# Attention over values in two passes of 96 and 32 keys instead of one pass of 128

**Profile.** One profiled execution on the slowest core, in us unless ns is written; L12 is line 12 of the kernel. 1 busy time (PEld: TensorE's weight loads), 2 busy tenths in 40 slices (PEclk: granted clock), 3 DMA queues, 4 the chain that ended last, 5 costly groups with the idle time before them and its releaser, 6 DMA issues.

```text
span 220.2 us, 2854 instructions
## 1 busy us (share of the span) xinstructions
PE 168.9 (77%) x876; PEld 90.3 (41%) x876; DVE 153.9 (70%) x529; ACT 99.9 (45%) x239; POOL 83.1 (38%) x146
## 2 busy tenths in 40 slices
PE   0593879799999976984699499769849699889910
PEld 0441242343434633541468356434426456435400
DVE  2658997888662378688599657777597557477971
ACT  2445949783666323170352315233516208354631
POOL 2511424631335050204657675418021220064882
PEclk9999999997999995599669758965997859999985
DMA  5930000000000000000000000000000000000011
GB/s 161 323 111 1 0 3 1 0 3 0 0 0 6 0 0 0 0 3 0 0 0 0 1 1 0 3 0 0 0 0 3 0 1 0 0 3 0 0 48 48
DMA packets 3025, 3.98 MB, mean 18 GB/s; under 512 B 169, under 2 KB 2602, under 8 KB 2883
## 3 DMA queue, kind: packets, MB, share of 16 engines
q1 hardware_dynamic: 3011, 3.80, 5.7%
HBM read 3.28 MB, written 0.52 MB: 17 GB/s over the span
## 4 chain that ended last, share of the span: by engine, by line
PE 45%; DVE 31%; ACT 8%; POOL 8%; issue 4%; DMA 1%; POOLq 1%; ACTq 0%
PE PS L985 36%; PE PS L992 7%; DVE stats L660 3%; POOL rstd L363 3%; DVE even L693 2%; DVE odd L290 2%; PE PS L1035 2%; DVE hq L694 2%; DVE mv L663 2%; DVE ha L686 1%; DMA xbuf<-x_dram 1%; POOL hq L399 1%; ACT odd L444 1%; DVE mxx L912 1%; ACT xbuf L453 1%
## 5 line engine op out<-in xcount | busy, mean ns | idle before, releaser
L376 POOL TENSOR_SCALAR_AFFINE_SELECT PR<-PR 128x256 f32<-128x256 f32 x32 | 15.5, 489 | 31.6 <-ACT PR L511 31.4
L360 POOL TENSOR_SCALAR veps<-mv 128x4 f32<-128x4 f32 x14 | 3.2, 228 | 60.2 <-DVE mv L663 60.2
L985 PE MATMUL PS<-PR,odd 128*32 128x512 f32 (+3 forms) x128 | 24.4, 466 | 1.5 <-POOL PR L376 1.3
L511 ACT ACTIVATE PR<-PS 128x1024 f32<-128x1024 f32 (+3 forms) x32 | 21.6, 705 | 6.5 <-PE PS L985 6.5
L985 PE MATMUL PS<-identb 128*128 128x512 bf16 x63 | 18.9, 448 | 0.6 <-POOL rstd L363 0.4
L444 ACT ACTIVATE even<-PS 128x384 f32<-128x384 f32 (+4 forms) x24 | 11.5, 495 | 15.4 <-PE PS L992 14.2
L985 PE MATMUL PS<-we,xtbuf 128*128 128x512 f32 x32 | 16.4, 591 | 0.0
L985 PE MATMUL PS<-wguT,xtbuf 128*128 128x352 f32 x32 | 13.8, 593 | 1.7 <-ACT even L554 1.0
L363 POOL TENSOR_TENSOR rstd<-veps,mhalf 128x4 f32<-128x4 f32 x14 | 14.5, 1039 | 1.2
L992 PE MATMUL PS<-cst,even 128*90 128x128 f32 (+1 forms) x56 | 10.7, 333 | 4.9 <-ACT even L593 3.5
L992 PE MATMUL PS<-cst,xbuf 128*128 128x128 f32 x28 | 7.4, 356 | 7.9 <-DVE xbuf L681 6.7
(11 more groups left out here) (196 smaller groups left out, 393.6 us busy)
## 6 DMA issues: line engine op xcount, KB each, us to landing
wm<-wmid_dram SPq DMA_DIRECT2D x1, 1075.0 KB, 8.4
xbuf<-x_dram SPq DMA_DIRECT2D x2, 256.0 KB, 3.6
we<-wexp_dram SPq DMA_DIRECT2D x1, 512.0 KB, 10.8
out_dram<-hbuf SPq DMA_DIRECT2D x2, 256.0 KB, 2.3
wg<-wgu_dram SPq DMA_DIRECT2D x1, 352.0 KB
ebf<-ebias_dram SPq DMA_DIRECT2D x1, 260.0 KB
cst<-consts_dram SPq DMA_DIRECT2D x1, 217.5 KB, 3.2
wd<-wdn_dram SPq DMA_DIRECT2D x1, 176.0 KB, 9.9
```

Of the source, the lines that this page charges most:

```text
L376: nc.gpsimd.affine_select(out=p, in_=p, pattern=[[0, 2], [1, P]], compare_op=ALU.is_ge, fill=0.0, base=0, channel_multiplier=-1).then_inc( ...
L511: nc.scalar.activation(PR[:, n % SLOTS, :, 0:w], PS[:, 2 * (n % 2):2 * (n % 2) + 2, 0:w], ACT.Exp, scale=8.0).then_inc(exp_done, 1)
L985: return nc.tensor.matmul(out_, lhsT, rhs, start=start, stop=stop, skip_group_check=True)
```

**Starting point.**

| what | value |
|---|---|
| time, median of 3 runs | 219.42 us (218.54 to 221.6) |
| profiled execution, its own time | 221.94 us |
| its span | 220.2 us |
| mean granted TensorE clock | 0.866 |
| PE busy | 168.9 us (77%), 876 instructions |
| PE weight loads busy | 90.3 us (41%) |
| DVE busy | 153.9 us (70%) |
| ACT busy | 99.9 us (45%) |
| POOL busy | 83.1 us (38%) |
| chain that ended last, shares | PE 45%, DVE 31%, ACT 8%, POOL 8%, issue 4% |
| products of exponentials and values | 128 records, 24.4 us busy |

**Reference program.**

```python
qkv = xn @ w_qkv                       # xn = layernorm(x), 3 * 64 columns
q, k, v = map(to_heads, jnp.split(qkv, 3, axis=-1))
q, k = _l2norm(q), _l2norm(k)
sim = jnp.einsum('bhid,bhjd->bhij', q, k) * 8.0
sim = jnp.where(causal_mask, sim, jnp.finfo(sim.dtype).min)
attn = jax.nn.softmax(sim, axis=-1)
o = jnp.einsum('bhij,bhjd->bhid', attn, v)
o = o.transpose(0, 2, 1, 3).reshape(b, n, -1)
return o @ w_out
```

**Change tried.** Each product over 128 keys becomes two that add into the same PSUM strip: over keys 0 to 95 and over keys 96 to 127. The order within a unit is: head 0 over 96 keys, head 1 over 96, head 0 over 32, head 1 over 32. The other engines' instructions, the waits and the operands in memory stay.

```diff
@@ -1054,10 +1054,12 @@
                 pe.wait_ge(qkv_used[b], V_COPIED)
                 if b and j == 0:
                     pe.wait_ge(o_read[g][b - 1], 1)
-                for i in range(2):
-                    at = STRIP * (2 * pair + i)
-                    last = mm(PS[at:at + STRIP, 4 + g, j * P:S], Vpad[b][:, j, 4 * g + 2 * pair + i, :],
-                              PR[:, n % SLOTS, i, 0:S - j * P], start=(j == 0), stop=(j == T - 1))
+                for keys in (slice(0, 3 * STRIP), slice(3 * STRIP, P)):
+                    for i in range(2):
+                        at = STRIP * (2 * pair + i)
+                        last = mm(PS[at:at + STRIP, 4 + g, j * P:S], Vpad[b][keys, j, 4 * g + 2 * pair + i, :],
+                                  PR[keys, n % SLOTS, i, 0:S - j * P], start=(j == 0 and keys.start == 0),
+                                  stop=(j == T - 1 and keys.stop == P))
                 last.then_inc(pv_done, 1)
```

**Predicted.** TensorE was taken to set the pace from about 23 to 71 us. Of 21.6 us added, 6.9 from the first batch item and 10.3 from the second remained: 219.4 + 17.2 = 236.6, called 237 us, range 229 to 243.

**After the run.** The edit cost 11.4% of the run time.

The changed kernel took 250.9 us (median of four executions, 245.36 to 258.25), the kernel before 220.51 us beside it. The ratio is 1.1139, with a 95% interval from 1.0973 to 1.1305. It is taken over executions within 1.5% of the fastest, so it is smaller than the quotient of the two medians.

The account below looks back on a forecast made before the run.

Parts of the forecast that it names:

- the term for TensorE's clock: In the attention: clock already 0.86 of full speed from 45 to 57.5 us, so 236.6 us was raised to 237.
- more columns in a row: On TensorE in the attention: more columns in a row may keep the clock lowered for longer; 237 us said after 236.6.
- a second pass costs what the first does: Each split unit grows by 0.99, 0.78, 0.57 or 0.36 us for 512, 384, 256 or 128 columns; 21.6 us in all.
- a term that the forecast put at nothing: Within a split unit: keys do not count; 96 keys cost what 128 did, and 32 keys cost that again.
- idle time of TensorE: First item's 10.8 us use 1.84 + 2.03 us idle; some 0.5 us of the second's hide behind the next normalisation.
- 221 us by overlap: Rival in the split units: 32-key pass runs beside the 96-key one at 0.1 us a unit; 221 us, one in ten.
- The two heads of a pass: Within a split unit: the two heads write different strips and should still run side by side.
- the second batch item: Second item's 10.8 us fall where TensorE is full; some 0.5 us hide at the end, leaving 10.3 us.

**Why the prediction missed the size.**

The forecast was 237 us, 17 more than before, within 229 to 243. The kernel took 250.9 us, 30 more. The direction was right. The step that failed was the term for TensorE's clock: 0.4 us in the forecast, 9 to 15 us or more as measured. Its mechanism was wrong too: the forecast put it down to more columns in a row, but the clock stayed at half for longer behind products over fewer keys, with the same columns.

**The columns.** The forecast said that a second pass costs what the first does, whatever its number of keys, since a product's time goes by its columns: 21.6 us of TensorE time for all 32 units. In the changed kernel a unit of 512 columns went from 1.05 to 2.03 us at the full clock, and units of 384, 256 and 128 grew by 0.76, 0.55 and 0.34: 21 us for all 32. The Trainium skill, page "TensorE: Matmul & The Clock Gate", section "Why this matters for your kernels", says that a single product over 32 rows takes as long as one over 128; this trace agrees, since at the full clock two passes over 32 keys took the same 1.48 us for 384 columns as two over 128.

**Two parts in the added passes.** That 21.6 and 21 agree is in part luck, since two errors cancel. With two passes over all 128 keys a unit of 512 columns takes 1.91 us, so a second pass of the same shape adds 0.86 us, less than the forecast's 0.99; that makes 17.2 us over 32 units. With 96 and 32 keys a unit takes 0.12 us more, 3.8 over 32 units, a term that the forecast put at nothing. In the trace it stands mostly at the change of rows: the first record over 32 rows starts 0.53 us behind the last pair over 96 rows, where between two passes over 128 rows it is 0.43. "TensorEngine Tiling (Array Packing)" of the Trainium skill, section "Key Properties", says that a change of tiling mode drains TensorE; the delay at the change fits that.

**What that costs on the path.** The forecast let idle time of TensorE take up 4.4 us. With two passes over all 128 keys, which leave the clock nearly as it was, the kernel took 232.4 us, 11.4 more than before. The added 17.2 us less the 4.4 are 12.8, and in the profiles the attention ended 12.3 us later. So this step held.

**Overlap of the passes.** The forecast gave one in ten to 221 us by overlap. No overlap was seen: the unit of 512 columns stayed at 2.03 us also with the second pass sent to other strips of the bank. Whether passes into two banks would overlap was not tried. The two heads of a pass do run side by side, as was assumed: in the kernel before, the unit of two heads and 512 columns took 1.05 us, and a single fp32 product of 512 columns 1.02 us.

**The clock: the main cause of the miss.** The forecast saw 0.86 in one stretch before and added 0.4 us. Of the 30 us between the medians, the second pass explains 11.4 (the 232.4 us of two passes over 128 keys) and the change of rows about 3.8; about 15 us are left, and the profiles show the clock in their place. The least that can be put on it comes from the fastest execution: 245.36 us is 12.8 more than the slowest with two passes over 128 keys, so 9 us without the change of rows. In the profile of the changed kernel, the longest of its first four executions, the granted clock over the attention was 0.72 in place of 0.97, 49 us at 1.2 GHz, of which 37.6 in one piece from 61 to 98.6 us. During that piece TensorE was occupied all the time, with split products at 3.77 us in place of 2.03. The columns in a row were not the reason: two passes over 128 keys have the same, and the clock over their attention was 0.95.

What the runs show of its cause begins with the falls. Between 18 and 21 us, at a gap of TensorE ahead of the first changed product, the clock fell in every profile but that of the kernel before. It fell again in or just behind the small products of the weight preparation (rows of 1, 77 or 90) in the kernel before (at 52.0 us), with the split (61.0), with the split in item 1 alone (51.5), with the second pass in other strips (69.5) and ahead of the block of dense products (60.5), but not with two passes over 128 keys. And it fell while split units ran back to back: at 105.4 us in the changed kernel, and with twice 32 keys at 47.8 us. So the small products are one place of a fall, not the only one.

What differs most is how long it then stays at half. Behind the small products that was 3.4 us in the kernel before, and with 96 and 32 keys 37.6 us in the changed kernel, 37.5 with the split in item 1 alone and 54.6 with the second pass in other strips. From the fall at about 20 us it was 6.8 us with products over 128 keys, whether once or twice, and 23.9 us with twice 32 keys; with 96 and 32 keys it was 10.2 us in the changed kernel and 27.3 us with the second pass in other strips, so the keys are not all of it. Over the whole kernel, twice 128 keys took 232.4 us, 96 and 32 keys 250.9 (245.36 to 281.1 in eight executions), and twice 32 keys 276.7 (274.16 to 279.67). The passes and columns are the same in all three, and the last has no change of shape within a unit, so the low clock does not need the switching.

How the clock came back points the same way. A block of twelve full 128-row bf16 products, 4.9 us long, set behind the small products, was followed by the full clock: it held from 67.3 to 94.7 us under the same split products, and the attention ended 11.6 us earlier. Without that block, long stretches ended just behind other products over 128 rows: at 98.6 us in the changed kernel, 89.0 with the split in item 1 alone and 116.2 with twice 32 keys, each within 0.7 us behind a pair of fp32 records of 128 rows by 512 columns. Yet 128-row transposes of 1 to 2 us inside those stretches did not end them, and with the second pass in other strips the same pair of fp32 records did not either.

The Trainium skill, page "TensorE: Matmul & The Clock Gate", section "What's actually happening", says that the clock goes by how busy TensorE has been recently. If busy means occupied in the profile, this case doesn't agree: 39.00 of 39.00 us busy, at a clock of 0.52. What the block shows fits its rule that activity releases the throttle.

**Where the split sits.** The forecast gave the second batch item 10.3 us of the 17.2. With that item's products split alone the kernel took 247.0 us, 26 more than before: its units follow the small products, and 37.5 us ran at half clock. It was not tried with item 0 alone, nor with passes of 64 and 64 keys, where both passes have the same number of rows.

What stays open is why the same kernel spends a different time at half clock from one execution to the next (245.4 us at a mean clock of 0.861 up to 281.1 at 0.739). The split widened that spread, with twice 128 keys all four executions lay within 0.4 us; what starts the fall at a given moment was not isolated. Nor is it shown whether the block worked by its full rows or by the 4.9 us that it put between the small products and the split ones.

**What to carry to other kernels.**

In this kernel a matrix product over fewer rows was not cheaper in time, and it made the work behind it dearer. Before splitting products or cutting their rows, look at the granted clock row next to TensorE's busy row, and price the stretch at half clock as a case of its own. Look for gaps and small products just ahead of the changed ones, since in this kernel the clock fell there most often, and what followed went with how long it stayed down. A short block of dense products at that place may pay for itself: it did in the one pair of profiles (a span of 245.4 against 256.5 us), while the times of all executions overlap.

**What was not expected of the hardware.**

- TensorE can be occupied without a gap and still stay at 1.2 GHz: 39 us at a clock of 0.52 with 96 and 32 keys, 68 us at 0.50 with twice 32 keys. With 128 keys it was at half for 3.4 us in the attention of the kernel before.
- The full clock can hold under split products, from 32 to 60 us in the changed kernel and from 67.3 to 94.7 us behind the block. It can also be lost under them: it fell at 105.4 us in three split units run back to back.
- Going from 96 to 32 rows within a unit costs 0.12 us at full clock (2.03 against 1.91 us).
